# A transformer block on one core: another order of its last stages, and x of three groups added by VectorE instead of by accumulating stores

## The diff under test

The late stages run as h(0), h(1), o(0), h(2), o(1), o(2), with two buffers each for the split inputs and hidden tiles. The transposes of group 3 go into h(0), those of group 5 into h(1). c2 is no longer loaded as two prepared halves but once as raw weights, and split by ScalarE and VectorE beside h(1). x of groups 4, 6 and 7 (ADDED) is loaded plainly into three buffers that the transposes have left, VectorE adds it to the normed tile, and SyncE stores the tile; only 16 tiles keep the accumulating store. Measuring and norming are placed anew. A semaphore of the attention's output bias is merged into that of the constants.

```diff
-        nc_hi, nc_lo = at("nc_hi", 80, [P, KD, G], F32R), at("nc_lo", 88, [P, KD, G], F32R)
+        nc_hi, nc_lo = ([at(f"{n}{i}", kb_, [P, KD, G], F32R) for i, kb_ in enumerate(kbs)] for n, kbs in (("nc_hi", (80, 164)), ("nc_lo", (88, 96))))
         c1_hi, c1_lo = at("c1_hi", 136, [P, KD, SH], F32R), at("c1_lo", 104, [P, KD, SH], F32R)
         c2_hi, c2_lo = at("c2_hi", 112, [P, KS, D], F32R), at("c2_lo", 120, [P, KS, D], F32R)
         hsc = [at(f"hsc{i}", 144 + 2 * i, [P, G]) for i in range(2)]
-        hc_hi, hc_lo = at("hc_hi", 148, [P, KS, G], F32R), at("hc_lo", 156, [P, KS, G], F32R)
-        x2c = at("x2c", 164, [P, GT, D])
+        hc_hi, hc_lo = ([at(f"{n}{i}", kb_ + 24 * i, [P, KS, G], F32R) for i in range(2)] for n, kb_ in (("hc_hi", 148), ("hc_lo", 156)))
+        ADDED = EARLY[2:]
+        x2c = {g: at(f"x2c{g}", kb_, [P, GT, D]) for g, kb_ in zip(ADDED + LATE[-1:], (128, 64, 72, 136))}
+        c2_raw = at("c2_raw", 8 * LATE[-1], [P, KS, D])
...
-        places = [(what, i, m) for i in range(len(LATE)) for what in ("h", "o") for m in range(GT)]
+        late_order = (("h", 0), ("h", 1), ("o", 0), ("h", 2), ("o", 1), ("o", 2))
+        places = [(what, i, m) for what, i in late_order for m in range(GT)]
         def beside(counts):
             upto = [sum(counts[:n]) for n in range(len(counts) + 1)]
             assert upto[-1] == len(e_tiles)
             return {what: e_tiles[upto[n]:upto[n + 1]] for n, what in enumerate(places)}
-        measured = beside((0, 0, 2, 2, 1, 1, 1, 1, 2, 2, 2, 2, 1, 1, 1, 1) + (0,) * 8)
-        normed_in = beside((0, 0, 0, 0, 0, 0, 2, 2, 0, 0, 1, 1, 2, 2, 2, 2, 1, 1, 1, 1, 1, 1, 0, 0))
+        measured = beside((0,) * 5 + (1, 3, 2, 1, 1, 1, 1, 3, 3, 2, 2) + (0,) * 8)
+        normed_in = beside((0,) * 8 + (1, 1, 1, 2, 1, 1, 1, 1, 2, 2, 2, 2, 2, 1, 0, 0))
...
+        add_in = {what: [tile for tile in (y_of[places[n - 1]] if n else []) if tile[0] in ADDED] for n, what in enumerate(places)}
+        add_order = [tile for what in places for tile in add_in[what]] + [(LATE[-1], j) for j in range(GT)]
+        add_use = {tile: n for n, tile in enumerate(add_order)}
...
+            def load_x2(g):
+                sp.dma_start(x2c[g][:, :, :], out_groups[g]).then_inc(n3c_in[ADDED.index(g)] if g in ADDED else f_in[g], 16)
             load_f(EARLY[0])
             load_f(EARLY[1])
             load_f(LATE[0])
             load_f(EARLY[2])
             load_f(EARLY[3])
-            load_n3(2)
             load_f(LATE[1])
             load_f(EARLY[4])
+            sp.wait_ge(c_split, KS)
             load_f(LATE[2])
-            sp.dma_start(x2c[:, :, :], out_groups[LATE[2]]).then_inc(f_in[LATE[2]], 16)
-            for j in range(GT):
-                sp.wait_ge(y_added, j + 1)
-                sp.dma_start(out_tiles[GT * LATE[2] + j], f[LATE[2]][:, j, :]).then_inc(late_stored, 16)
-            sp.wait_ge(late_stored, 16 * GT)
-            sp.wait_ge(stored, 16 * (NT - GT))
+            sp.wait_ge(tc_full, KD * len(LATE))
+            for g in ADDED:
+                load_x2(g)
+            sp.wait_ge(sc_full, KS * len(LATE))
+            load_x2(LATE[2])
+            for n, (g, j) in enumerate(add_order):
+                sp.wait_ge(y_added, n + 1)
+                sp.dma_start(out_tiles[GT * g + j], f[g][:, j, :]).then_inc(late_stored, 16)
+            sp.wait_ge(late_stored, 16 * len(add_order))
+            sp.wait_ge(stored, 16 * (NT - len(add_order)))
...
-                if m == 0 and i > 0:
-                    act.wait_ge(fc_full, GT * i)
+                if m == 0 and i > 1:
+                    act.wait_ge(fc_full, GT * (i - 1))
                 act.wait_ge(sc_free, n + 1)
-                act.activation(hc_hi[:, m, :], hsc[m % 2][:, :], ACT.Copy).then_inc(hc_hi_done, 1)
+                act.activation(hc_hi[i % 2][:, m, :], hsc[m % 2][:, :], ACT.Copy).then_inc(hc_hi_done, 1)
...
-            def load_c(n, i, c, w):
-                act.dma_start(w[:, :, :].rearrange("p k h -> p (k h)").bitcast(F32), ws_dram[i, c]).then_inc(c_in[n], 16)
+            def c2_hi_part(k):
+                act.wait_ge(c_in[1], 16)
+                act.activation(c2_hi[:, k, :], c2_raw[:, k, :], ACT.Copy).then_inc(c_hi_done, 1)
             nc_hi_part(0, 3)
             act.wait_ge(oe_full, NRT - 1)
-            load_c(1, 0, 1, c1_lo)
+            act.dma_start(n3c[1][:, :, :], n3_groups[LATE[1]]).then_inc(n3c_in[1], 16)
+            act.dma_start(c1_lo[:, :, :].rearrange("p k h -> p (k h)").bitcast(F32), ws_dram[0, 1]).then_inc(c_in[0], 16)
             scale_row(PRE)
-            act.dma_start(n3c[1][:, :, :], n3_groups[LATE[1]]).then_inc(n3c_in[1], 16)
-            load_c(2, 1, 0, c2_hi)
-            load_c(2, 1, 1, c2_lo)
+            act.dma_start(c2_raw[:, :, :], sw2.rearrange("(k p) d -> p k d", p=P)).then_inc(c_in[1], 16)
+            act.dma_start(n3c[2][:, :, :], n3_groups[LATE[2]]).then_inc(n3c_in[2], 16)
+            for k in range(KD):
+                nc_hi_part(1, k)
             for what, i, m in places:
                 if what == "h":
                     gelu_c(i, m)
-                if what == "h" and m == KS - 1 and i + 1 < len(LATE):
+                if (what, i) == ("h", 1):
+                    c2_hi_part(m)
+                if (what, i, m) == ("h", 1, 1):
                     for k in range(KD):
-                        nc_hi_part(i + 1, k)
+                        nc_hi_part(2, k)
                 for g, j in y_of[what, i, m]:
                     normed(g, j)
             normed(*y_order[-1])
...
-            def add_x2(j):
-                g = LATE[-1]
+            def add_x2(g, j):
+                if j == 0 and g in ADDED:
+                    dve.wait_ge(n3c_in[ADDED.index(g)], 48 if g == ADDED[0] else 32)
                 dve.wait_ge(y_normed, y_use[g, j] + 1)
-                dve.tensor_tensor(f[g][:, j, :], f[g][:, j, :], x2c[:, j, :], ALU.add).then_inc(y_added, 1)
+                dve.tensor_tensor(f[g][:, j, :], f[g][:, j, :], x2c[g][:, j, :], ALU.add).then_inc(y_added, 1)
+            def c2_lo_part(k):
+                dve.wait_ge(c_hi_done, k + 1)
+                dve.tensor_tensor(c2_lo[:, k, :], c2_raw[:, k, :], c2_hi[:, k, :].bitcast(F32), ALU.subtract).then_inc(c_split, 1)
+            nc_lo_parts(1)
             waiting = []
             for what, i, m in places:
                 if what == "h":
                     hc_lo_part(i, m)
+                    if i == 1:
+                        c2_lo_part(m)
                 else:
                     late_tile(i, m)
                 for run in waiting:
                     shifts(run)
+                for tile in add_in[what, i, m]:
+                    add_x2(*tile)
                 if what == "o" and i == len(LATE) - 1 and m >= 2:
-                    add_x2(m - 2)
+                    add_x2(LATE[-1], m - 2)
                 waiting = runs[what, i, m]
-                if what == "h" and m == KS - 1 and i + 1 < len(LATE):
-                    nc_lo_parts(i + 1)
+                if (what, i, m) == ("h", 1, 1):
+                    nc_lo_parts(2)
                 for g, j in measured[what, i, m]:
                     early_tile(g, j)
-            add_x2(GT - 2)
+            add_x2(LATE[-1], GT - 2)
             for run in waiting:
                 shifts(run)
-            add_x2(GT - 1)
+            add_x2(LATE[-1], GT - 1)
...
-                if g == LATE[-1]:
+                if (g, j) in add_use:
                     return
                 pool.wait_ge(y_normed, y_use[g, j] + 1)
...
-                    pe.wait_ge(n3c_in[0], 16)
+                    pe.wait_ge(n3c_in[0], 32)
...
-                    pe.wait_ge(c_in[1], 16)
+                    late_turn(1)
+                    pe.wait_ge(c_in[0], 16)
...
+                    if i == 1 and m == 1:
+                        late_turn(2)
...
-            pe.wait_ge(c_in[0], 16)
-            for i in range(len(LATE)):
-                late_h(i)
-                if i + 1 < len(LATE):
-                    late_turn(i + 1)
+            for what, i in late_order:
+                if what == "h":
+                    late_h(i)
+                    continue
                 if i == 0:
-                    pe.wait_ge(c_in[2], 32)
+                    pe.wait_ge(c_split, KS)
                 late_o(i)
```

More of the change, by code:

```diff
@@ L295, in sandwich_kernel @@
         y_use = {tile: n for n, tile in enumerate(y_order)}
+        add_in = {what: [tile for tile in (y_of[places[n - 1]] if n else []) if tile[0] in ADDED] for n, what in enumerate(places)}
+        add_order = [tile for what in places for tile in add_in[what]] + [(LATE[-1], j) for j in range(GT)]
+        add_use = {tile: n for n, tile in enumerate(add_order)}
         front_in, consts_in, late_in = sem("front_in"), sem("consts_in"), sem("late_in")
         consts_set, iotas_set = sem("consts_set"), sem("iotas_set")
-        HALF_SET, ONES_SET, PICK_SET, GATE_ZERO, F_ZERO, ZEROS_SET = range(1, 7)
```

(45 more changed lines are left out.)

## What the kernel has to compute

```python
x = x + _layernorm(_L0_attn_ref(_layernorm(x), ...))
# _L0_ffn_ref of n3 = _layernorm(x):
    out_e  = einsum(gelu(einsum(xf, w1) + b1), w2) + b2
    routed = einsum('ne,ned->nd', gates, out_e)
    shared = gelu(xf @ shared_w1 + shared_b1) @ shared_w2 + shared_b2
x = x + _layernorm(routed + shared)
```

## Baseline

| | before |
|---|---|
| median of 3 runs | 976.0 us (974.62 to 976.1) |
| the profiled execution: own time / span | 971.62 us / 969.8 us |
| PE busy / DVE busy / ACT busy / POOL busy | 890.1 / 630.9 / 433.2 / 397.4 us |
| TensorE's granted clock, mean | 0.972 |
| DMA queue q0 (software), share of 16 engines | 25.2% |
| chain that ended last: PE / DVE / issue / ACT / DMA | 47 / 11 / 6 / 6 / 3% |
| of it, DMA c_lo<-shared_scratch | 2% |

### Its profile

The page is one execution under the profiler, slowest core; times in us unless marked ns, Lnnn a source line. Parts: engine busy times, 40 slices in busy tenths (PEclk is TensorE's granted clock), DMA queues, the critical chain, the costliest instruction groups (busy, mean ns, idle before and its releaser), DMA issues.

```text
span 969.8 us, 14772 instructions
## 1 busy us (share of the span) xinstructions
PE 890.1 (92%) x4558; PEld 732.2 (76%) x4558; DVE 630.9 (65%) x1358; ACT 433.2 (45%) x825; POOL 397.4 (41%) x328
## 2 busy tenths in 40 slices
PE   1999999999999899899999888799999999996985
PEld 1888877877888577677777677688888888885774
DVE  5757967966965766457556567466656666563774
ACT  4145245245253232241222436366666666663563
POOL 3356356456454000000000000467777776751563
PEclk9999999999999899899999898799999999998998
DMA  8226878878644886776433889397788787869998
GB/s 294 88 88 239 309 261 297 288 270 310 217 152 174 337 345 230 303 261 236 163 133 120 323 324 265 93 234 142 150 148 161 148 147 137 153 98 335 349 149 155
DMA packets 86842, 209.03 MB, mean 216 GB/s; under 512 B 11480, under 2 KB 19928, under 8 KB 81392
## 3 DMA queue, kind: packets, MB, share of 16 engines
q1 hardware_dynamic: 61760, 159.21, 45.3%
q0 software_dynamic: 19936, 44.65, 25.2%
q10 hardware_dynamic: 5072, 4.23, 1.5%
HBM read 117.05 MB, written 91.01 MB: 215 GB/s over the span
## 4 chain that ended last, share of the span: by engine, by line
PE 47%; DVE 11%; issue 6%; ACT 6%; DMA 3%; POOL 3%; DVEq 0%; ACTq 0%; POOLq 0%
PE bank L1511 5%; PE bank L1512 5%; PE bank L1513 5%; PE bank L1711 4%; PE bank L1709 3%; PE bank L1710 3%; PE bank L1696 3%; PE bank L1728 3%; PE bank L1726 3%; PE bank L1727 3%; PE bank L1718 2%; DMA c_lo<-shared_scratch 2%; PE bank L1506 2%; ACT n L716 1%; DMA f_scratch<-fo 1%
## 5 line engine op out<-in xcount | busy, mean ns | idle before, releaser
L1460 POOL DMA_INDIRECT f_scratch<-ro,dst x71 | 112.5, 1584 | 50.9 <-issue 23.4
L1511 PE MATMUL bank<-wkv_hi,h_hi 128*128 128x512 f32 x256 | 101.2, 395 | 3.8 <-issue 3.8
L1452 POOL DMA_INDIRECT xr<-n_scratch,ids x71 | 70.0, 986 | 76.6 <-issue 50.0
L1512 PE MATMUL bank<-wkv_lo,h_hi 128*128 128x512 f32 x256 | 100.2, 391 | 0.0
L1513 PE MATMUL bank<-wkv_hi,h_lo 128*128 128x512 f32 x256 | 100.1, 391 | 0.0
L1264 DVE TENSOR_TENSOR ro<-bank,b2b 128x512 f32<-128x512 f32 x71 | 49.1, 692 | 64.5 <-PE bank L1728 53.8
L1709 PE MATMUL bank<-we,x_hi 128*128 x284 | 86.3, 304 | 0.2 <-DVE x_lo L1244 0.2
L1711 PE MATMUL bank<-we,x_lo 128*128 x284 | 80.6, 284 | 0.0
L1710 PE MATMUL bank<-we,x_hi 128*128 x284 | 80.5, 283 | 0.0
L613 ACT ACTIVATE sq<-kb 128x512 f32<-128x512 f32 x32 | 20.2, 633 | 125.9 <-DVE kb L907 125.9
L1511 PE MATMUL bank<-wo_hi,q_hi 128*128 128x512 f32 x128 | 54.7, 427 | 7.4 <-DVE fo L1096 3.8
(11 more groups left out here) (226 smaller groups left out, 2534.6 us busy)
## 6 DMA issues: line engine op xcount, KB each, us to landing
xg<-in_X SPq DMA_DIRECT2D x16, 1024.0 KB, 7.9
we<-expert_scratch SPq DMA_DIRECT2D x6, 2048.0 KB, 12.0
w_lo<-in_w SPq DMA_DIRECT2D x16, 512.0 KB, 5.4
expert_scratch<-w_hi SPq DMA_DIRECT2D x16, 512.0 KB, 2.8
expert_scratch<-w_lo SPq DMA_DIRECT2D x16, 512.0 KB, 4.3
q_scratch<-qh SPq DMA_DIRECT2D x8, 1024.0 KB, 3.9
q_scratch<-qb SPq DMA_DIRECT2D x8, 1024.0 KB, 6.0
q_hi<-q_scratch SPq DMA_DIRECT2D x8, 1024.0 KB, 4.8
```

The lines of the kernel that those rows point to most:

```text
L1452: pool.indirect_dma_start(xr[u][:, :], None, n3_dram, bass.IndirectOffsetOnAxis(ids[:, i:i + 1], 0)).then_inc(row_in[u], 16)
L1460: pool.indirect_dma_start(f_dram, bass.IndirectOffsetOnAxis(dst[:, i:i + 1], 0), ro[i % NRO][:, :], None, compute_op=ALU.add).then_inc(r_s ...
L1511: pe.matmul(dst, hi(k), w_hi(k), start=(k == 0), stop=False)
L1512: pe.matmul(dst, hi(k), w_lo(k), start=False, stop=False)
```

## On the chip

New time over old: 0.9971, so close to no change.

| | before | after |
|---|---|---|
| median of 20 runs | 976.19 us (974.62 to 978.27) | 973.31 us (969.75 to 976.25) |
| ratio, 95% interval | | 0.9971 (0.9963 to 0.998) |
| profiled execution: own time / span | 971.62 / 969.8 us | 972.4 / 970.6 us |

The kernel became 2.9 us faster, where 9 us were forecast. One of the experiments gives a second trace of before.

What follows compares the result with a forecast made beforehand. From about 873 us TensorE was taken to set the pace, held up by data others owe it. 11.6 + 5 - 1 - 3 - 4 gave about 9 us less: 967.0 us, range 962 to 973.

Steps and rivals of the forecast that it cites:

- The failed step: Late stages, all terms but VectorE's adds: 11.6 us and 5 us gained, 1 us and 3 us given back.
- removed pauses: TensorE's idling before the output stages: 7.2 us at the first and 2.2 us at each further one would go, 11.6 us.
- slow starts and smaller pauses: TensorE in the late stages: slower first matmuls behind pauses (0.63 us, not 0.39) and minor idling, estimated at 5 us saved.
- The queue for c1_lo: Load of c1_lo, now queued behind n3c[1]: estimated to give back 1 us.
- The start of o(0): First output stage: the last split and four c2 pieces end on VectorE, estimated to give back 3 us.
- The cause of the 7.18 us pause: TensorE's idling before the first output stage: put on the c2 low-half load, which held 16.01 us in the chain of waits.
- VectorE's pace in o(1) and o(2): Late tiles with two adds take VectorE 3.4 us against TensorE's 2.7, giving back about 4 us.
- The tail: From the last late add to the end, 961.84 to 969.8 us before: stays at 8 us.
- The stores lie off the path: Loads of x and plain stores replacing 12 accumulating stores: off the path, with no time booked.
- The slow case: VectorE, in order, meets a late f or x load and passes 11 us through: about 979 us; slower had chance 0.07.

## Afterwards

### Why the prediction was wrong

Forecast were 967.0 us with a range of 962 to 973; measured were 973.31 us, 0.3 us outside it. The direction was right, the gain a third of the forecast. Below, h(i) and o(i) are the hidden and the output stage of the i-th late group, c1 and c2 the weights of the two, f holds the tiles that are measured and normed beside them, and the x part is the half of the change that adds x of three groups by VectorE and stores them plainly, in place of 12 accumulating stores.

**The main cause.** The new order takes 12.7 us of TensorE's pauses away (7.18 + 2.16 + 0.30 + 0.81 + 2.21 in the trace of before) and makes 10.2 us of new ones, and what is left is lost again to a VectorE that takes the last tile 2.7 us after TensorE's last matmul. By itself the reorder gains nothing: in the new order with all 28 accumulating stores kept the kernel took 977.2 us against 976.0. There the arithmetic ended at 964.9 us, but the stores, begun 13 us later than before, kept the DMA engines full until about 971 us. The x part takes 12 of these stores out of that pile, and with it the kernel is 2.9 us faster than before; in the old order the x part alone gained nothing either (ratio 0.9998). With the x part's loads and plain stores but without its 12 adds the changed kernel took 968.5 us: the stores' relief is worth 8.4 us (ratio 1.0013 to 0.9927) and the adds on VectorE's path give 4.3 us of it back (0.9927 to 0.9971). That it is their late start that lets the stores pile up is read from two traces (in the trace of before the last plain store lands in 2.0 us, in that of the new order with all 28 in 7.3 us); no run moved their start alone.

**The failed step** is the sum for everything but the adds. It booked 11.6 us of removed pauses and 5 us of slow starts and smaller pauses, and gave back only 1 us and 3 us: 12.6 us in all. The kernel without the adds gained 7.1 us (ratio 0.9927). What came in place of its terms, from the trace of after and the first trace of before, in which the estimate of 5 us is the term furthest off:

- Slow starts and smaller pauses: 1.3 us instead of 5. The smaller pauses that went are 1.1 us (0.30 + 0.81). The 320 matmuls of these stages, without the pauses, run 74.0 us after and 74.2 before (over all kept traces the difference is larger, see below). o(0) still begins behind a pause, of 3.66 us, and its first five microseconds run at a mean granted clock of 0.66 of 2.4 GHz, as before.
- The queue for c1_lo, the low half of c1: 2.2 us instead of 1 (1.24 us for the transposes' input, 0.99 us for c1_lo).
- The start of o(0): 3.66 us, near the estimate of 3.
- h(1): a pause of 0.60 us behind ScalarE, not in the sum.
- h(2): not in the sum either, which gave VectorE and ScalarE no time of their own there. VectorE needed 15.7 us from the end of o(0)'s work to the first tile of o(1), 4.35 of them idle, first behind ScalarE, which had three norms in order ahead of h(2)'s first GELU. With six norms moved behind h(2), the 15.7 us became 13.8 and the idling 2.5, of which 1.6 us still end with ScalarE and 0.9 us with GpSimd; the whole kernel's ratio, 0.996 (0.9948 to 0.9972), does not stand clear of 0.9971. From h(2) on TensorE's pauses (3.7 us) and VectorE's later end (2.7 us) come to 6.3 us, where the sum had 4 for the adds.

In this pair of traces that leaves nothing of the gain: 12.7 + 0.2 - 2.2 - 3.7 - 0.6 - 6.3 = 0.1 us.

**The cause of the 7.18 us pause was read too simply.** The prediction put it on the c2 load, as the chain of waits did. That load had landed at 890.96 us, 4.1 us before the pause ended; what came last was VectorE's last split, which stood in order behind two measurements that waited for a load of f. With these measurements moved, the pause fell to 3.71 us, now ended by the load, and the kernel before gained 1.8 us by that one list (ratio 0.9982, 0.9967 to 0.9997).

**VectorE's pace in o(1) and o(2)** was right in kind and nearly in size: late tiles with two adds came 3.22 us apart (3.4 were forecast), and the adds cost 4.3 us by the ratios and 3.0 us in the traces (4 forecast). **The tail** of 8 us behind the last late add held: 962.65 to 970.6 us.

**"The stores lie off the path"** holds for the old order as far as the net shows: replacing them left the time as it was (ratio 0.9998), though the adds cost something there too (a pause in h(2) of 1.52 us instead of 0.30), so that a small relief is not excluded. It is false in the new order without the x part, where the stores set the end. So the two parts of the change came out the other way round: the reorder was to give 12.6 us and gave nothing alone, the x part was to cost 4 us and gave 4.1 (ratio 1.0013 to 0.9971). That the direction of the whole was right is in part luck.

**The slow case** of about 979 us does not follow from the prediction's own terms: 11 us of VectorE's new work in place of 4 give about 974 us, and the late load that was to come with it had no price.

**The two traces against the medians.** From the start of h(0) to the end the first trace of before and that of after both take 94.8 us; a second trace of before takes 97.1, with nearly the same pauses (12.4 us) and a lower granted clock behind them (0.50 against 0.65 in the first 5 us of o(0)), so that the same 320 matmuls run 76.7 us instead of 74.2. In the other kept traces they run 76.3 and 73.0 us in the old order (with the measurements moved, and with the x part) and 72.7, 73.9 and 72.7 us in the new one (with all accumulating stores, without the adds, with the norms moved). On average over four traces each, the new order saves 1.7 us there, and the two sets overlap. That the kernel before, which has three pauses over 2 us ahead of output stages where the new one has one, loses more to this in most of its runs would explain the medians' 2.9 us; it fits these traces and is not shown for the timed runs.

### What to carry to other kernels

When a reorder closes the gaps of one engine, ask what else had used the time they gave: here late stores, begun 13 us later, no longer drained before the arithmetic ended (until 12 of them were replaced), and VectorE and ScalarE, whose lists the kernel sets in one order, had lost the idle time that hid their extra work. A pause in the chain of waits may have two causes that end within a few microseconds; the instruction that ran just before the pause's end names the last one, and the order of its engine's list says what that one waited for. Two parts that gain nothing alone (the new order at a ratio of 1.0013, the x part at 0.9998) can gain together (0.9971), so each part is worth a run with and without the other.

### What the runs showed of the hardware

- Accumulating stores cost the DMA engines about twice a plain transfer's time per byte here. In the trace of before, from 860 to 970 us, GpSimd's queue (28 such stores and six scatters with addition) moved 8.96 MB in 50.8% of the 16 engines' time, 55.9 us; SyncE's queue, mostly loads, moved 11.54 MB in 28.4%, 31.2 us. That is 160 against 370 GB/s. With the engines full, the reordered kernel with all its accumulating stores moved 203 to 208 GB/s from 950 to 958 us, where only these stores ran; the kernel before moved 387 GB/s from 895 to 900 us, where only plain loads ran.
- When they pile up, the issuing engine slows as well: 0.94 us a store in the changed kernel (median of 16), 2.3 us (median) in the last 17 of the reordered kernel without the x part.
- The clock granted behind a pause differs between executions of one kernel: 0.65 and 0.50 in the first 5 us of the same stage behind pauses of 7.18 and 7.29 us. The Trainium skill, page "TensorE: Matmul & The Clock Gate", section "What's actually happening", says that the number of slow matmuls at a kernel's start varies from run to run; behind this pause in mid-kernel the two traces agree, with 8 and 14 matmuls of over 0.5 us before the later 0.39 us.
